# Graph attention on eight cores: bias into the features, a floor row into the sums, and the last chunk ended whole

## Chip, cores, metric

One Trainium2 chip, all 8 cores, each core one graph of the batch; the cores do not talk to each other. The metric is the device time in microseconds of the slowest core.

## The reference

Per graph (1500 nodes, 64 features), H = 4 heads of D = 16:

```python
h = jnp.maximum(_layernorm(x, axis=-1), 0.0)
feats   = einsum('nf,hfo->hno', h, kernel)
scores  = einsum('hnd,hmd->hnm', h @ attention_kernel, h @ attention_kernel_2)
masked  = leaky_relu(adj * scores, 0.2) / sqrt(16) + where(adj == 0, -1e9, 0)
attn    = softmax(masked, axis=-1) * (adj != 0)
out     = x + relu(einsum('hnm,hmo->nho', attn, feats) + bias)
```

Each node has itself as neighbour, so every softmax has at least one term that is not masked. The rows of attn sum to 1: a bias added to every row of feats comes out as the bias once.

## The kernel before

**Tiling.** The 1500 target nodes are 3 chunks of CN = 500 columns, the 1500 source nodes are 12 tiles of P = 125 partitions. A unit u is one (chunk, tile) pair, 36 in all; a unit has two steps i (PAIRS = 2, two heads each), so there are 72 steps. The inputs of tiles 0 to 3 are prepared ahead of step 0, those of tiles 4 to 7 and 8 to 11 ("late", k = 1 and 2) in between the steps: PE_AT puts their matmuls at steps 0, 1, 6, 8 and 10, `("feats", 2)` at step 10.

**A step.** PE makes scores from `self_4k` (first_scores), DVE takes max(., 0) and adds the mask in PSUM (relu_mask, L856 for two adjacent banks at once, L862 twice where they aren't adjacent), PE adds scores from `self_k` on top (second_scores), ACT takes exp into `probs` (L695), and PE sums `probs` against `feats` (sum_half, L1117, eight matmuls of 32 rows by half the columns for every step). PE's order at step i is: second_scores(i), the early items of PE_AT (6, 8 and 10), first_scores(i + 2), the other items of PE_AT, then half a unit's sums of two steps earlier. A feature tile is 32 wide per head: 16 features, a column of ones that makes the denominator, and zeros. PE takes its instructions strictly in that order, so a sum that waits holds back the scores behind it.

**Waits that the change touches.** relu_mask(i) waits for mask_made >= i // 2 + 1. sum_half waits for feats_made at tiles 0, 4 and 8 of the first chunk. ACT reads the features out of PSUM (read_feats, L662) ahead of step 0 and inside steps 1 and 10, between the step's two exps.

**POOL's order, written out by hand (from L611 on).** part_weights (needs w_stacked), rstd_of(1), scale_late(1), part_late(1), masks 0, 1, 2, part_proj(1), rstd_of(2), mask 3, scale_late(2), part_late(2), masks 4 and 5, part_proj(2) (LATE_PROJ_AT = 5), masks 6, 7, 8 and so on with small constants between, and at the end finish(0), finish(1) and finish_half. A mask is made at L537 from `adj_f`. Ahead of part_weights POOL only fills constants.

**SP's queue.** x, the first 500 columns of the adjacency (L412); then it waits for x and for w_stacked; then the rest of adjacency group 0 (L415), groups 1 and 2 (L417), bias_bc (L418, used by the general branch alone), bias_sp (L419), x_sp (L420, the residual for the end). The `spread` DMAs (L431) and groups 3 to 8 (L439) follow.

**The end.** Chunks 0 and 1 are turned by DVE (L868) and ended by POOL in finish(c), beside the steps. The last unit is split in two halves of the columns: scores, relu, exp (L702) and sums of half 0, then of half 1. Both halves' sums lie in one PSUM bank, and PE waits for the turn of half 0 before it sums half 1. DVE turns a half (L873), then den (L883), reciprocal (L886), scale (L889); half 1 is ended by DVE (bias L894, relu and residual L898), half 0 by POOL (L603, L606, L608). ACT stores half 0, SP stores half 1. Between PE's two last sums stand seven matmuls of a range check (L1039, L1041); its result goes through ACT (L678) and PE (L1046) to DVE's flag (L903), on which each engine branches. The general branch isn't taken with these inputs.

Of the kernel before, what the change touches and what calls it, by code (L numbers as in the profile page):

```python
# [20 lines left out]
P = 125  # L21
# [54 lines left out]
def gat_program(nc, x, x_spans, adj_t, adj, w, bias, bias_spans, out):  # L76
# [8 lines left out]
    with ctx:  # L85
# [26 lines left out]
        bias_sp = sb("bias_sp", [128, D], f32)  # L112
# [29 lines left out]
        feats = sb("feats", [P, TILES, H, OC], f32)  # L142
# [4 lines left out]
        probs = sb("probs", [P, RING, 2, CN], f32)  # L147
        turned = sb("turned", [128, CHUNKS, SPANS, OC], f32)
        den = sb("den", [128, CHUNKS, SPANS], f32)
# [84 lines left out]
        den_v = sem("den_v")  # L234
        end_v = [sem("end_v_%d" % half) for half in range(2)]
        den_g = sem("den_g")
        out_v = sem("out_v")
        biased = sem("biased")
# [46 lines left out]
        TURNED_HALVES = (slice(0, HALF), slice(HALF, BANK))  # L285
# [121 lines left out]
        def _(sp):  # L407
# [4 lines left out]
            sp.dma_start(adj_f[:, 0, 0:CN], adj_t[0][:, 0:CN]).then_inc(adj_first, 16)  # L412
            sp.wait_ge(x_loaded[1], 16)
# [4 lines left out]
            sp.dma_start(bias_bc[:, :], bias.to_broadcast([P, H * D])).then_inc(bias_loaded, 16)  # L418
            sp.dma_start(bias_sp[:, :], bias_spans).then_inc(spans_loaded, 16)  # L419
# [46 lines left out]
        def _(pool):  # L466
# [107 lines left out]
            nc.gpsimd.memset(feats[:, :, :, D:D + 1], 1.0).then_inc(zero_made, 1)  # L574

            def finish(c):
# [3 lines left out]
                nc.gpsimd.tensor_scalar(den[:, c, :], turned[:, c, :, D], TINY, None, ALU.max).then_inc(den_g, 1)  # L580
                pool.wait_ge(den_g, 3 * c + 1)
                pool.wait_ge(minus_made, 1)
                nc.gpsimd.tensor_tensor(rec[:, c, :], den[:, c, :], minus_one[:, :], ALU.pow).then_inc(den_g, 1)  # L583
                pool.wait_ge(den_g, 3 * c + 2)
                nc.gpsimd.tensor_tensor(r, turned[:, c, :, 0:D], rec[:, c, :].unsqueeze(2).to_broadcast([128, SPANS, D]),
                                        ALU.mult).then_inc(den_g, 1)
                if c == 0:
                    pool.wait_ge(spans_loaded, 32)
                pool.wait_ge(den_g, 3 * c + 3)
                nc.gpsimd.tensor_tensor(r, r, bias_sp[:, :].unsqueeze(1).to_broadcast([128, SPANS, D]), ALU.add)\  # L590
                  .then_inc(biased, 1)
                pool.wait_ge(biased, c + 1)
# [3 lines left out]

            def finish_half():

                c, t = ENDS[CHUNKS - 1]
                r = res[:, c, t, :]  # L600
                spans = t.stop - t.start
                pool.wait_ge(end_v[0], 1)
                nc.gpsimd.tensor_tensor(r, r, bias_sp[:, :].unsqueeze(1).to_broadcast([128, spans, D]), ALU.add)\  # L603
                  .then_inc(biased, 1)
                pool.wait_ge(biased, CHUNKS)
                nc.gpsimd.tensor_scalar(r, r, 0.0, None, ALU.max).then_inc(rectified, 1)  # L606
                pool.wait_ge(rectified, CHUNKS)
                nc.gpsimd.tensor_tensor(r, r, x_sp[:, c, t, :], ALU.add).then_inc(finished, 1)  # L608
# [6 lines left out]
            make_mask(1)  # L615
            make_mask(2)
            part_proj(1)
            rstd_of(2)
# [24 lines left out]
            finish_half()  # L643
# [4 lines left out]
        def _(act):  # L648
# [12 lines left out]
            def read_feats(k, bank):  # L661
                nc.scalar.activation(feats[:, JT * k:JT * k + JT, :, 0:D].rearrange("p t h o -> p (t h) o"),  # L662
# [25 lines left out]
            def exps(i):  # L688
# [4 lines left out]
                if i < LAST:  # L693
                    for hh in range(2):
                        nc.scalar.activation(probs[:, i % RING, hh, :], bank_of(("score", i, hh))[0:P, 0:CN], ACT.Exp,  # L695
# [3 lines left out]
                else:  # L699
                    for half, part in enumerate(HALVES):  # L700
                        act.wait_ge(second_s, LAST + 1 + half)
                        nc.scalar.activation(probs[:, i % RING, :, part], score_pair(i, part, half), ACT.Exp,  # L702
# [36 lines left out]
            read_hT(1)  # L739
            for i in range(STEPS):  # L740
# [7 lines left out]
            with act.If(go == 1):  # L748
# [9 lines left out]
                for k in range(1, CHUNKS):  # L758
                    act.wait_ge(g_prep, 2 * CHUNKS + k)
                    nc.scalar.activation(feats[:, JT * k:JT * k + JT, :, 0:D].rearrange("p t h o -> p (t h) o"),  # L760
# [15 lines left out]
        def _(dve):  # L776
# [93 lines left out]
            def turn_half(half):  # L870
                c, t = ENDS[CHUNKS - 1 + half]
                dve.wait_ge(summed, 2 * UNITS - 1 + half)
                nc.vector.transpose(turned[:, c, t, :].rearrange("p b o -> p (b o)"), acc_of(c)[:, TURNED_HALVES[half]])\  # L873
                  .then_inc(acc_turned, 1)

            def end(part, half):

                c, t = ENDS[CHUNKS - 1 + half]
                r, o = res[:, c, t, :], turned[:, c, t, :]
                spans = t.stop - t.start  # L880
                if part == "den":
                    dve.wait_ge(acc_turned, CHUNKS + half)
# [107 lines left out]
        def _(pe):  # L990
# [275 lines left out]
```

## Time and profile before

| | us |
|---|---|
| runs shown | 110.08, 112.08, 111.78 (median 111.78) |
| profiled execution | 110.74 |
| its span, slowest core (core 4) | 109.0 |
| spans of the other seven cores | 106.2 to 107.3 |
| last operation of the kernel's end on core 4 (L898) | ends at 106.87 |

The profiled execution's time stands 1.7 above its span, and 1.0 below the median of the runs.

### The profile page before, as it was taken

How to read it: one execution, taken by the hardware profiler on the slowest of the kernel's cores; microseconds unless marked ns; L12 is line 12 of the kernel's file. 1: busy time of each engine (PE TensorE's matmuls, PEld its weight loads, DVE VectorE, ACT ScalarE, POOL GpSimd, SP SyncE). 2: the span in 40 equal slices, each digit the busy share in tenths (PEclk: the TensorE clock that was granted, in tenths of full speed). 3: DMA queues.
4: the chain of work that ended last, by engine and by line, in shares of the span. 5: the costliest groups of instructions: out<-in, count | busy, mean ns of one | idle time of the engine just before them, and what ended most of it. 6: DMA issues, size and time to landing. Idle time of an engine off the chain costs nothing.

```text
span 109.0 us, 2604 instructions; the slowest of 8 cores (106.2 to 109.0 us)
## 1 busy us (share of the span) xinstructions
PE 99.5 (91%) x938; PEld 34.4 (32%) x938; DVE 95.8 (88%) x118; ACT 88.6 (81%) x174; POOL 61.7 (57%) x103
## 2 busy tenths in 40 slices
PE   5956799999999999999999999999999999999940
PEld 2222525223343333333323333332333333333310
DVE  3698796487779999999999999999999999999282
ACT  0789357669988999999889999999988999999820
POOL 6139926960198942989989999985099300000040
PEclk9999855579999999999999999999999999999998
DMA  3929998544623389985054000000000100000001
GB/s 63 216 61 292 260 288 255 174 99 124 252 53 93 66 276 314 420 276 214 0 173 203 6 0 0 0 6 33 15 3 6 48 0 0 6 0 0 3 0 51
DMA packets 4335, 11.86 MB, mean 109 GB/s; under 512 B 866, under 2 KB 2914, under 8 KB 4322
## 3 DMA queue, kind: packets, MB, share of 16 engines
q1 hardware_dynamic: 3858, 11.40, 32.9%
q10 hardware_dynamic: 464, 0.30, 1.5%
q8 instruction: 7, 0.11, 0.4%
q14 instruction: 6, 0.05, 0.2%
HBM read 10.27 MB, written 0.39 MB: 98 GB/s over the span
## 4 chain that ended last, share of the span: by engine, by line
PE 76%; DVE 7%; ACT 6%; issue 3%; POOL 3%; ACTq 2%; DVEq 0%
PE ring_ps L1067 38%; PE ring_ps L1117 35%; ACT probs L695 3%; ACT L717 1%; ACTq L715 1%; DVE ring_ps L856 1%; ACTq L713 1%; POOL rstd L481 1%; PE ring_ps L1026 1%; DVE turned L873 1%; PE ring_ps L1016 1%; POOL mask L537 1%; DVE centred L789 1%; DVE normed_twice L815 1%; POOL parted L503 1%
## 5 line engine op out<-in xcount | busy, mean ns | idle before, releaser
L695 ACT ACTIVATE probs<-ring_ps 125x500 f32<-125x500 f32 x142 | 75.9, 585 | 7.7 <-PE ring_ps L1067 4.2
L856 DVE SCALAR_TENSOR_TENSOR ring_ps<-ring_ps,mask 125x1000 f32<-125x1000 f32 x62 | 70.8, 1202 | 4.5 <-PE ring_ps L1067 3.9
L1117 PE MATMUL ring_ps<-probs,feats 125*32 125x256 f32 (+1 forms) x576 | 46.2, 393 | 0.4 <-DVE turned L873 0.2
L1067 PE MATMUL ring_ps<-self_k,other_k 64*125 64x500 f16 (+1 forms) x146 | 31.8, 434 | 0.2 <-DVE ring_ps L856 0.2
L1067 PE MATMUL ring_ps<-self_4k,other_k 64*125 64x500 f16 (+1 forms) x146 | 29.2, 390 | 1.2 <-DVE self_4k L829 0.8
L537 POOL TENSOR_SCALAR mask<-adj_f 125x500 bf16<-125x500 f32 x36 | 21.3, 611 | 4.4 <-DMA adj_f<-adj_t 3.7
L1117 PEld LDWEIGHTS ring_ps<-probs,feats 125*32 125x32 f32 x576 | 11.5, 108 | 25.7 <-issue 15.0
L1067 PEld LDWEIGHTS ring_ps<-self_k,other_k 64*125 64x125 f16 x146 | 9.9, 132 | 29.9 <-DVE ring_ps L856 22.1
L1067 PEld LDWEIGHTS ring_ps<-self_4k,other_k 64*125 64x125 f16 x146 | 11.6, 137 | 3.3 <-ACT probs L695 1.5
L862 DVE SCALAR_TENSOR_TENSOR ring_ps<-ring_ps,mask 125x500 f32<-125x500 f32 x18 | 11.4, 681 | 0.8 <-PE ring_ps L1067 0.8
L603 POOL TENSOR_TENSOR res<-res,bias_sp 128x128 f32<-128x128 f32 x1 | 0.5, 453 | 19.4 <-DVE res L889 19.4
L567 POOL TENSOR_TENSOR norm_sq<-clipped 128x500 bf16<-128x500 f16 x6 | 6.1, 1019 | 0.5
L518 POOL TENSOR_SCALAR high<-proj_sb 128x500 f16<-128x500 f32 x2 | 1.2, 608 | 8.9 <-ACT proj_sb L672 8.9
L583 POOL TENSOR_TENSOR rec<-den,minus_one 128x16 f32<-128x16 f32 x2 | 5.9, 2932 | 0.2
L1125 PE MATMUL ring_ps<-warm 128*128 128x512 bf16 x10 | 4.4, 632 | 1.2 <-DVE warm L906 1.2
L717 ACT ACT_TABLE_LOAD x1 | 1.3, 1283 | 3.3 <-issue 3.3
L564 POOL TENSOR_SCALAR clipped<-high 128x500 f16<-128x500 f16 x6 | 3.6, 602 | 0.5
L486 POOL TENSOR_SCALAR w_kept<-w_sb 128x192 f32<-128x192 f32 x1 | 0.9, 894 | 4.1 <-DMA w_sb<-w 4.1
L662 ACT ACTIVATE feats<-ring_ps 125x256 f32<-125x256 f32 x3 | 1.2, 384 | 2.3 <-PE ring_ps L1024 1.7
L580 POOL TENSOR_SCALAR den<-turned 128x16 f32<-128x16 f32 x2 | 0.5, 258 | 3.9 <-DVE turned L868 3.8
L873 DVE STREAM_TRANSPOSE turned<-ring_ps 128x256 f32<-128x256 f32 x2 | 0.9, 450 | 1.8 <-PE ring_ps L1117 1.8
L1125 PEld LDWEIGHTS ring_ps<-warm 128*128 128x128 bf16 x10 | 1.3, 143 | 3.4 <-issue 2.2
(103 smaller groups left out, 68.6 us busy)
## 6 DMA issues: line engine op xcount, KB each, us to landing
adj_f<-adj_t SPq DMA_DIRECT2D x8, 1000.0 KB, 7.9
adj_f<-adj_t SPq DMA_DIRECT2D x1, 750.0 KB, 4.5
x_sp<-x_spans SPq DMA_DIRECT2D x1, 384.0 KB, 11.6
x_sb<-x SPq DMA_DIRECT2D x1, 256.0 KB, 3.1
out<-res SPq DMA_DIRECT2D x2, 128.0 KB, 1.7
adj_f<-adj_t SPq DMA_DIRECT2D x1, 250.0 KB, 5.0
other_k<-high SPq DMA_DIRECT2D x4, 62.5 KB, 2.5
other_k<-low SPq DMA_DIRECT2D x4, 62.5 KB, 2.2
```

Of the source, the lines that this page charges most:

```text
L537: nc.gpsimd.tensor_scalar(mask[:, u, :], adj_f[0:P, g % ADJ_RING, CN * m:CN * m + CN], -1.0, MASK, ALU.add, ALU.mult).then_inc(mask_made, 1)
L564: nc.gpsimd.tensor_scalar(clipped[:, :], high[:, n, :], CLIP, -CLIP, ALU.min, ALU.max)\
L567: nc.gpsimd.tensor_tensor(norm_sq[:, n, :], clipped[:, :], clipped[:, :], ALU.mult)\
L583: nc.gpsimd.tensor_tensor(rec[:, c, :], den[:, c, :], minus_one[:, :], ALU.pow).then_inc(den_g, 1)
L695: nc.scalar.activation(probs[:, i % RING, hh, :], bank_of(("score", i, hh))[0:P, 0:CN], ACT.Exp, scale=EXP_SCALE).then_inc(exp_made, 1)
L717: nc.scalar.activation(primed[:, :], eps[0:1, :], ACT.Sqrt).then_inc(table_primed, 1)
L856: ins = nc.vector.scalar_tensor_tensor(both, both, 0.0, mask[:, i // PAIRS, :].unsqueeze(1).to_broadcast([P, 2, CN]), ALU.max, ALU.add)
L862: ins = nc.vector.scalar_tensor_tensor(one, one, 0.0, mask[:, i // PAIRS, :], ALU.max, ALU.add)
L873: nc.vector.transpose(turned[:, c, t, :].rearrange("p b o -> p (b o)"), acc_of(c)[:, TURNED_HALVES[half]])\
L1067: ins = mm(bank_of(("score", i, 2 * half + hh))[0:P, part], other_k[rows(hh), m // JT, pr, tile(m % JT)], moving[rows(hh), c, pr, part], s ...
L1117: ins = mm(acc_of(c)[32 * h:32 * h + OC, part], feats[:, m, h, :], probs[:, (PAIRS * u + pr) % RING, hh, part], start=m == 0 and half == 0 ...
L1125: mm(acc_of(n % CHUNKS), warm[:, 0:128], warm[:, :], start=True, stop=True)
```

## The change

- SP: bias_bc is loaded before the wait for x and w_stacked. bias_sp is gone. In its place a DMA brings the bias into row 125 of tile 0 of `feats` (64 floats, four pieces of 16), behind adjacency groups 0 to 2.
- `feats` and `probs` get a 126th partition. POOL fills partitions 96 to 125 of two slots of `probs` with TINY. Tile 0 of each chunk is summed over 126 rows: the 126th adds TINY to the denominator and TINY times the bias to the numerator.
- POOL: add_bias(k) adds the bias in place to four tiles of `feats`, after ACT has read them; it stands after mask 1 (k = 0), after part_proj(1) (k = 1), after part_proj(2) and before mask 6 (k = 2). sum_half waits for feats_biased instead of feats_made, and in every chunk's first unit for row_loaded.
- finish(c) loses den and bias. finish_half is gone.
- The last chunk: PE sums half 1 without waiting for a turn, the range check's matmuls come after it; DVE turns the whole chunk, and finish_last ends it by a reciprocal, one (max with 0, times reciprocal), and one add of x. Both stores wait for that.
- The `warm` tile of the first matmuls is filled with 1.0 instead of 0.0.

```diff
             sp.dma_start(adj_f[:, 0, 0:CN], adj_t[0][:, 0:CN]).then_inc(adj_first, 16)
+            sp.dma_start(bias_bc[:, :], bias.to_broadcast([P, H * D])).then_inc(bias_loaded, 16)
             sp.wait_ge(x_loaded[1], 16)
             sp.wait_ge(w_stacked, 32)
...
-            sp.dma_start(bias_bc[:, :], bias.to_broadcast([P, H * D])).then_inc(bias_loaded, 16)
-            sp.dma_start(bias_sp[:, :], bias_spans).then_inc(spans_loaded, 16)
+            sp.dma_start(feats[P:P + 1, 0, :, 0:D], bias.rearrange("o (h d) -> o h d", d=D)).then_inc(row_loaded, 16)
             sp.dma_start(x_sp[:, :, :, :].rearrange("p c b d -> p (c b d)"), x_spans).then_inc(spans_loaded, 16)
...
+            def add_bias(k):
+                pool.wait_ge(feats_made, k + 1)
+                pool.wait_ge(bias_loaded, 16)
+                f = feats[0:P, JT * k:JT * k + JT, :, 0:D]
+                by_head = bias_bc[:, :].rearrange("p (h d) -> p h d", d=D)
+                nc.gpsimd.tensor_tensor(f, f, by_head.unsqueeze(1).to_broadcast([P, JT, H, D]), ALU.add)\
+                  .then_inc(feats_biased, 1)
...
+            pool.wait_ge(zero_made, 2)
+            nc.gpsimd.memset(probs[96:P + 1, 0:PAIRS, :, :], TINY).then_inc(tiny_made, 1)
...
             make_mask(1)
+            add_bias(0)
             make_mask(2)
             part_proj(1)
+            add_bias(1)
...
                 if u == LATE_PROJ_AT:
                     part_proj(2)
+                    add_bias(2)
...
-            act.wait_ge(finished, CHUNKS)
+            act.wait_ge(out_v, 1)
             store(act, len(ENDS) - 2)
...
+            def finish_last():
+                c = CHUNKS - 1
+                r, o = res[:, c, :, :], turned[:, c, :, :]
+                dve.wait_ge(acc_turned, CHUNKS)
+                nc.vector.reciprocal(rec[:, c, :], o[:, :, D]).then_inc(rec_v, 1)
+                dve.wait_ge(rec_v, 1)
+                nc.vector.scalar_tensor_tensor(r, o[:, :, 0:D], 0.0, rec[:, c, :].unsqueeze(2)
+                                               .to_broadcast([128, SPANS, D]), ALU.max, ALU.mult).then_inc(scaled_v, 1)
+                dve.wait_ge(scaled_v, 1)
+                dve.wait_ge(spans_loaded, 16)
+                nc.vector.tensor_tensor(r, r, x_sp[:, c, :, :], ALU.add).then_inc(out_v, 1)
...
-            nc.vector.memset(warm[:, :], 0.0).then_inc(warm_made, 1)
+            nc.vector.memset(warm[:, :], 1.0).then_inc(warm_made, 1)
...
-            for half in range(2):
-                turn_half(half)
-                end("den", half)
-                end("rec", half)
-                end("scale", half)
-            end("bias", 1)
-            end("relu", 1)
+            turn(CHUNKS - 1)
+            finish_last()
...
-                    if half == 1:
-                        pe.wait_ge(acc_turned, CHUNKS)
...
-                        pe.wait_ge(feats_made, m // JT + 1)
-                part = HALVES[half]
+                        pe.wait_ge(feats_biased, m // JT + 1)
+                    if u == 0:
+                        pe.wait_ge(row_loaded, 16)
+                part, summed_rows = HALVES[half], slice(0, P + 1 if m == 0 else P)
...
+            sum_half(half // 2, half % 2)
             prepare(("norm",))
-            sum_half(half // 2, half % 2)
             prepare(("top",))
```

## Rows read from the trace of the kernel before

**Rows 1.** Spans and mean granted clock of two cores (the slowest is core 4).
```profile
core 4: 109.0 us, clock 0.949
core 5: 106.3 us, clock 0.997
```

**Rows 2.** Busy time by stretch, core 4: us, PE, PEld, DVE, ACT, POOL, then PEclk.
```profile
12.66:22.90 10.24, 10.07 (x55) 3.97 (x56) 7.32 (x9) 5.99 (x12) 7.10 (x11) 0.50 0.75 221
...
36.00:98.00 62.00, 61.57 (x652) 20.10 (x648) 61.98 (x64) 57.48 (x109) 39.18 (x54) 1.00 0.26 90
```

**Rows 3.** Timeline, core 4, around step 12: start, length, engine, count, idle time before.
```profile
31.46 1.75 POOL L537 TENSOR_SCALAR mask<-adj_f 125x500 bf16<-125x500 f32 x3
...
32.09 0.38 ACT L662 ACTIVATE feats<-ring_ps 125x256 f32<-125x256 f32 x1
...
32.45 6.84 DVE L856 SCALAR_TENSOR_TENSOR ring_ps<-ring_ps,mask 125x1000 f32<-125x1000 f32 x6 [0.68 <-PE ring_ps L1067]
```

**Rows 4.** POOL's add of a bias in finish: min, median, max ns, starts.
```profile
L590 POOL TENSOR_TENSOR res<-res,bias_sp x2: 727/731/735, 72.6 to 82.9; 128x256 f32<-128x256 f32 x2
```

**Rows 5.** Timeline of POOL ahead of the weights, core 4.
```profile
2.05 0.74 POOL L571 MEMSET feats<- 125x768 f32 x1
...
7.13 0.89 POOL L486 TENSOR_SCALAR w_kept<-w_sb 128x192 f32<-128x192 f32 x1 [4.10 <-DMA w_sb<-w]
```

**Rows 6.** Timeline, core 4: POOL's part_late(2), DVE's step 6, PE's hT(2).
```profile
21.97 0.67 POOL L503 TENSOR_TENSOR parted<-normed,parted 125x256 f16<-125x256 f32 x1
...
23.41 2.34 DVE L856 SCALAR_TENSOR_TENSOR ring_ps<-ring_ps,mask 125x1000 f32<-125x1000 f32 x2 [0.46 <-PE ring_ps L1067]
...
25.54 0.38 PE L1005 MATMUL ring_ps<-ident,parted 125*128 125x125 f16 x4
```

**Rows 7.** The issue of bias_sp and its landing from there, core 4, then core 5.
```profile
9.09 0.35 SPq L419 DMA_DIRECT2D bias_sp<-bias_spans  x1
...
DMA to landing us min/median/max: 10.5/10.5/10.5
...
9.38 0.83 SPq L419 DMA_DIRECT2D bias_sp<-bias_spans  x1
...
DMA to landing us min/median/max: 10.9/10.9/10.9
```

**Rows 8.** Timeline of PE: the first sums of core 4, then of core 5.
```profile
19.60 1.08 PE L1117 MATMUL ring_ps<-probs,feats 125*32 125x256 f32 x8
...
18.34 0.64 PE L1117 MATMUL ring_ps<-probs,feats 125*32 125x256 f32 x8 [0.24 <-ACT probs L695]
```

**Rows 9.** Chain that ended last, core 4, its end: start, length, what.
```profile
102.06 0.61 ACT probs L702
...
102.80 0.67 PE ring_ps L1117 x8
...
104.10 0.65 PE ring_ps L1117 x8
...
106.58 0.29 DVE res L898
```

**Rows 10.** Rows of DVE that price the new end: min, median, max ns.
```profile
L868 DVE STREAM_TRANSPOSE turned<-ring_ps x2: 705/705/705, 50.5 to 78.1; 128x512 f32<-128x512 f32 x2
...
L886 DVE RECIPROCAL rec<-den x2: 203/203/203, 104.2 to 105.5; 128x8 f32<-128x8 f32 x2
...
L796 DVE TENSOR_TENSOR squared<-centred x2: 424/435/446, 4.0 to 7.9; 125x256 f32<-125x256 f32 x2
```

**Rows 11.** Timeline, core 4: the range check on ACT.
```profile
103.90 0.68 ACT L678 ACTIVATE excess<-ring_ps,minus_safe 128x500 bf16<-128x500 f32 x1 [0.77 <-PE ring_ps L1041]
```

**Rows 12.** PE on core 4 ahead of the fall of its clock at 12.66.
```profile
10.77 0.37 PE L1136 MATMUL ring_ps<-high,take_off 128*128 128x500 f16 x1 [0.85 <-ACT high L659]
```

**Rows 13.** Chain of core 4: a half unit's sums at the lower and the higher clock.
```profile
19.67 1.01 PE ring_ps L1117 x8
...
62.31 0.57 PE ring_ps L1117 x8
```

More of the change, by code:

```diff
@@ L73, with gat_program @@
               ("hT", 1): 4, ("proj", 1): 7, ("feats", 1): 7}
-def gat_program(nc, x, x_spans, adj_t, adj, w, bias, bias_spans, out):
+def gat_program(nc, x, x_spans, adj_t, adj, w, bias, out):
     import concourse.bass as bass
@@ L233, in gat_program @@
         minus_made = sem("minus_made")
-        den_v = sem("den_v")
-        end_v = [sem("end_v_%d" % half) for half in range(2)]
+        rec_v = sem("rec_v")
+        scaled_v = sem("scaled_v")
         den_g = sem("den_g")
         out_v = sem("out_v")
-        biased = sem("biased")
+        row_loaded = sem("row_loaded")
+        tiny_made = sem("tiny_made")
+        feats_biased = sem("feats_biased")
         rectified = sem("rectified")
@@ L587, in finish @@
                 if c == 0:
[L588 to L592, printed above, removed]
+                    pool.wait_ge(spans_loaded, 16)
+                pool.wait_ge(den_g, 2 * c + 2)
                 nc.gpsimd.tensor_scalar(r, r, 0.0, None, ALU.max).then_inc(rectified, 1)
@@ L595, in finish @@
                 nc.gpsimd.tensor_tensor(r, r, x_sp[:, c, :, :], ALU.add).then_inc(finished, 1)
[L597 to L608, printed above, removed]
             part_weights()
@@ L642, in _ @@
                 finish(c)
-            finish_half()
         @block.scalar
@@ L701, in exps @@
                         act.wait_ge(second_s, LAST + 1 + half)
-                        nc.scalar.activation(probs[:, i % RING, :, part], score_pair(i, part, half), ACT.Exp,
+                        nc.scalar.activation(probs[0:P, i % RING, :, part], score_pair(i, part, half), ACT.Exp,
                                              scale=EXP_SCALE).then_inc(exp_made, 1)
@@ L868, in turn @@
                 nc.vector.transpose(turned[:, c, :, :].rearrange("p b o -> p (b o)"), acc_of(c)).then_inc(acc_turned, 1)
[L870 to L882, printed above, removed]
-                    nc.vector.tensor_scalar(den[:, c, t], o[:, :, D], TINY, None, ALU.max).then_inc(den_v, 1)
-                elif part == "rec":
-                    dve.wait_ge(den_v, 2 * half + 1)
-                    nc.vector.reciprocal(rec[:, c, t], den[:, c, t]).then_inc(den_v, 1)
-                elif part == "scale":
-                    dve.wait_ge(den_v, 2 * half + 2)
-                    nc.vector.tensor_tensor(r, o[:, :, 0:D], rec[:, c, t].unsqueeze(2).to_broadcast([128, spans, D]),
-                                            ALU.mult).then_inc(end_v[half], 1)
-                elif part == "bias":
-                    dve.wait_ge(end_v[half], 1)
-                    dve.wait_ge(spans_loaded, 32)
-                    nc.vector.tensor_tensor(r, r, bias_sp[:, :].unsqueeze(1).to_broadcast([128, spans, D]), ALU.add)\
-                      .then_inc(end_v[half], 1)
-                else:
-                    dve.wait_ge(end_v[half], 2)
-                    nc.vector.scalar_tensor_tensor(r, r, 0.0, x_sp[:, c, t, :], ALU.max, ALU.add).then_inc(out_v, 1)
@@ L1112, in sum_half @@
                     if m % JT == 0 and c == 0:
-                        pe.wait_ge(feats_made, m // JT + 1)
-                part = HALVES[half]
+                        pe.wait_ge(feats_biased, m // JT + 1)
+                    if u == 0:
+                        pe.wait_ge(row_loaded, 16)
+                part, summed_rows = HALVES[half], slice(0, P + 1 if m == 0 else P)
                 for h in range(H):
                     pr, hh = divmod(h, 2)
-                    ins = mm(acc_of(c)[32 * h:32 * h + OC, part], feats[:, m, h, :],
-                             probs[:, (PAIRS * u + pr) % RING, hh, part], start=m == 0 and half == 0,
+                    ins = mm(acc_of(c)[32 * h:32 * h + OC, part], feats[summed_rows, m, h, :],
+                             probs[summed_rows, (PAIRS * u + pr) % RING, hh, part], start=m == 0 and half == 0,
                              stop=m == TILES - 1, skip_group_check=True)
@@ L1183, in _ @@
                     ins.then_inc(g_prep, 1)
-                for k in range(1, CHUNKS):
-                    pe.wait_ge(g_read, 2 * CHUNKS + k - 1)
+                for k in range(CHUNKS):
+                    pe.wait_ge(g_read, 2 * CHUNKS + k)
                     for j in range(JT):
@@ L1254 @@
             "bias": np.ascontiguousarray(bias),
-            "bias_spans": np.repeat(bias.reshape(H, D), OC, axis=0),
         })
```

29 lines of the change are left out of this document (13 added, 16 removed).

## The prediction

> **What bounds the kernel now.** I read the spans first, because the metric is the slowest core. Core 4 takes 109.0 and core 5 takes 106.3 [rows 1]. The table by stretch shows why: from 12.66 to 22.90 core 4's granted clock was 0.50, the lower of its two levels (1.2 GHz), and full (2.4 GHz) afterwards [rows 2]. The other cores fell for a shorter time or not at all. So there are some 2 us between core 4 and the rest, and a loss on the others in the first 20 us need not show in the metric.
>
> The same table tells what a delay is worth. From 36 to 98 DVE is busy 61.98 of 62.00 us and PE 61.57 [rows 2]. Two engines are saturated for the whole middle, at 1.13 us a step, so whatever DVE loses ahead of that stretch is not caught up: a delay there goes to the end in full. A gain counts only in the last few microseconds, which the chain shows as a single file: exp, sums, turn, and sums and turn again, then DVE's operations up to 106.87 [rows 9].
>
> **Change 1, the end: about -0.94 us.** Before, the last sums begin at 104.10, because they wait for the first half's turn, and DVE's last operation ends at 106.58 + 0.29 = 106.87 [rows 9]. After, the sums of half 1 wait only for the second exp. The first exp ended at 102.67 and the second, somewhat shorter, 0.46 later at 103.13 [rows 9]. The sums of half 0 began at 102.80; eight such matmuls are issued in 0.57 [rows 9, 13]. Half 1 therefore starts at 103.37 and ends 0.62 later, at 103.99. Then DVE: it starts the turn of 512 columns at 104.05, 0.705 long, to 104.76; 0.04 between dependent operations; a reciprocal of 16 columns, for which I take the 0.203 of 8 columns, to 105.00; max-and-multiply over 256 elements a partition, 0.43 by the row of equal size, 105.04 to 105.47; the add of x, the same, 105.50 to 105.93 [rows 10]. That is 106.87 - 105.93 = 0.94 less. If a two-input operation over 256 elements costs what POOL's does, 0.73 [rows 4], the gain shrinks by 0.6 to 0.34; if each costs no more than 0.29, the price of 128 elements [rows 9], it grows to 1.2. I take the row of DVE itself.
>
> What was hidden beside it: the range check's seven matmuls now come after the sums, 0.57 later. ACT's part, 103.90 to 104.67 with its read-out, moves to 104.5 to 105.25 [rows 11] and is still done before 105.93, so ACT is free for its store and the flag isn't late. Both stores now issue together; 64 KB each, no cost that I can see. POOL's finish loses work that hides beside DVE's saturated stretch: zero.
>
> **Change 2, add_bias(2) ahead of mask 6: +1.5 us.** This is the largest term and it isn't on the change's surface. POOL works strictly in order. Before, part_proj(2) ended at about 31.5 on core 4 and masks 6, 7, 8 followed from 31.46, 1.75 for three, so mask 6 was ready at 32.08. DVE's step 12 began at 32.45, and needs mask 6 (mask_made >= 7) [rows 3]. So it had only 0.37 of slack. After, add_bias(2) stands ahead of mask 6 and waits for the features of tiles 8 to 11, which ACT finishes reading at 32.09 + 0.38 = 32.47 [rows 3]: PE makes them at step 10, behind the scores. Then the add, 125 x 256 elements, 0.73 by the row of the same size and kind [rows 4], with 0.05 of waking to 33.25; then mask 6, 0.62 of the 1.75 [rows 3], to 33.9; and step 12 starts at 33.95 instead of 32.45. Behind it on DVE are all steps to 71, and PE's second_scores(12), and ACT's exps; DVE was back to back from 32.45 on. So +1.50 on every core, since the order is the same on each. Bounds: with an add of 0.62 +1.4; if the add took what a 125 x 500 mask does twice over, +2.0; below, if POOL were not in fact held up (the features ready before POOL comes), 0. Nothing else hides it: the masks' lead later on is several us, but this one mask has 0.37.
>
> **Change 3, the first sums wait for the row of the bias: 0 on core 4.** The row's DMA is in the place of bias_sp in SP's queue, behind 2.75 MB of adjacency. bias_sp was issued at 9.09 and landed 10.5 later, at 19.6; on core 5 at 9.38 + 10.9 = 20.3 [rows 7]. The first sums began at 19.60 on core 4 and at 18.34 on core 5 [rows 8]. So on core 5 PE would stand still up to 2.0 us, with the scores behind it, and the same on cores of full clock in general. On core 4, slow by its clock, the sums come as late as the row: 0, at most 0.5. The row issues some 0.6 earlier, but what decides is the data ahead of it; that shortens the wait at best to 1 on core 5. Core 5 would come to 106.3 + 2.0 + 1.5 - 0.94 = 108.9, still under core 4's 109.0 + 0.56 = 109.6. The Trainium skill (DMA: Bandwidth & Descriptors, "Two DMAs through the same engine are not ordered") says that within one queue of one engine descriptors start in order; the landing of bias_sp, 10.5 after its issue for 8 KB, agrees. By a reading in which small transfers go ahead, the row would land in 2 to 3 us and this term would be 0 on all cores.
>
> **Change 4, the rest: 0.** TINY into 2000 elements of 30 partitions: 768 elements took 0.74, so an estimate of 1.9, in POOL's 4.10 of idle time before the weights [rows 5]. If it were three times that it would cost 1.5; I take 0. add_bias(0), 0.73, stands ahead of part_proj(1), for whose input POOL has to wait in any case, and ahead of mask 2, which step 4 needs only long after: 0, and at most its own 0.7 if that cover were gone. add_bias(1), 0.73, pushes mask 3 and part_late(2): on core 4 part_late(2) ended at 22.64, now 23.4, and PE needs it at 25.54; mask 3 stands before it and is needed by 23.41 [rows 6]: 0, on a core of full clock up to 0.1. bias_bc's 31 KB moved ahead of the adjacency is in the way of the weights: 0 to 0.3, I take 0. Ones in place of zeros in `warm`: the same matmuls.
>
> **Sum.** 110.74 (span 109.0 and 1.74 around it) + 1.50 - 0.94 + 0 = 111.30. The median of the runs, 111.78, stands 1.04 above the profiled execution, so in its terms: 112.3, half a per cent slower, which a measurement can't tell from no change (some 2%, 2.2 us).
>
> **Rivals**
>
> A, *the mask is not late*. Then only the end counts: 110.74 - 0.94 = 109.8, in the runs' terms 110.8. For it: over the long stretch POOL is only 39.18 of 62 us busy [rows 2]. Against it: POOL's order and the 0.37. Chance 0.10.
>
> B, *the clock falls again on a core whose PE now waits*. Place: PE's new idle time at 18 to 20 (row) or at 34 to 35 (mask). On core 4 PE had only gaps and short matmuls, 0.37 with 0.85 idle before it, ahead of the fall at 12.66 [rows 2, 12]. At the lower clock a half unit's sums take 1.01 instead of 0.57 [rows 13], and PE, saturated, needs 2.0 a step instead of 1.13. A stretch of 10.24 at this level, as core 4 had, then loses 10.24 x (1 - 1.13/2.0) = 4.5. Core 5 with both waits: 108.9 + 4.5 + 1.74 = 115.1, in the runs' terms 116.2, or 3.9% slower. It decides from a stretch of about 7 us upwards (3 us lost on a core that stands level with core 4). Against it: between 23 and 36 core 4's PE also had to wait for others several times, the 0.68 of DVE is one of these places [rows 3], and its clock stayed full to the end. The Trainium skill (TensorE: Matmul & The Clock Gate, "What's actually happening") has activity release a throttle that is the default; by that rule the new idle time speaks for B, and core 4's own fall agrees. Chance 0.14.
>
> C, *the row holds the slowest core too*, since it lands later, or since the slowest core is then one whose sums come early. At worst that is the 2.0 of core 5, 113.3 (114.3 in the runs' terms), in the middle 1.0, 112.3 (113.3). For it: on core 4 the two moments, 19.6 and 19.60, stand side by side. Chance 0.10.
>
> Forecast: 0.66; with its own spread of the add and of the end, 111.0 to 113.6 in the runs' terms. From these: faster by over 2% 0.04 (A together with a lucky run), slower by over 2% 0.18 (B, and part of C), within 0.78. The range reaches down to A and up to C: 110.5 to 114.3; B lies outside.
>
> **What would show it.** In the profile after: on every core DVE idle some 1.5 us longer before step 12, released by POOL's mask, and add_bias's third instance starting right after the third read of the features. PE idle before its first sums, 1 to 2 us on cores of full clock, ended by the DMA into feats. From the last exp's end to DVE's last operation 2.8 instead of 3.75. Wrong would be: step 12's wait missing or well under 1 us; the slowest core one that was held by the row; a second stretch at the lower clock.

## The result, and the profile after

The kernel after took 113.31 us (median of 4 runs, 113.03 to 113.87), the one before 111.38 (median of 4, 110.08 to 112.08): ratio 1.0238, interval 1.0171 to 1.0306. It is slower, by 1.7 to 3.1%. Some executions of either kernel are slower as a whole, with a lower clock on half of the chip: the ratios and intervals go by the others alone, the times in us are medians of all, and a kernel without an interval had too few of the others. The profiled execution took 113.87, the slowest core again core 4, at 112.1 us instead of 109.0 [rows 1]. In plain medians the loss is 1.9 us. Measured again later (e12 below), the same kernel after took 113.18 and the kernel before 112.02, without an interval: the sign is the same, the size is known no better than that.

The forecast was 112.3, half a per cent slower and not to be told from no change, in a range of 110.5 to 114.3.

The spans of all cores after:

```profile
core 0: 110.1 us, clock 0.947
core 1: 110.3 us, clock 0.950
core 2: 110.0 us, clock 0.983
core 3: 107.8 us, clock 0.980
core 4: 112.1 us, clock 0.937
core 5: 108.9 us, clock 0.964
core 6: 111.2 us, clock 0.969
core 7: 107.9 us, clock 0.981
```

Every core's mean clock is below 0.985; before, core 5 had 0.997 [rows 1]. By the trace's record of the clock three cores had a stretch at the lower level (1.2 GHz) before (0, 4 and 6), all eight after, and on core 4 it lasted 13.7 us instead of 10.2. That is one execution of each, and this differs from execution to execution. The mean clock of every core is known for all of them: a mean under 0.955, which in the profiles goes with 10 us or more at the lower level, was found on 170 of 496 cores in 62 executions of the kernel before and on 31 of 64 in 8 of the kernel after, so the difference is there, but smaller than three against eight.

The timeline of POOL and DVE on core 4 around step 12, which answers to [rows 3]:

```profile
32.79 1.14 POOL L521 TENSOR_TENSOR low<-proj_sb,high 128x500 f16<-128x500 f32 x1
34.98 0.73 POOL L529 TENSOR_TENSOR feats<-feats,bias_bc 125x256 f32<-125x256 f32 x1 [1.05 <-ACT feats L656]
35.67 1.75 POOL L544 TENSOR_SCALAR mask<-adj_f 125x500 bf16<-125x500 f32 x3
...
36.38 2.31 DVE L851 SCALAR_TENSOR_TENSOR ring_ps<-ring_ps,mask 125x1000 f32<-125x1000 f32 x2 [2.19 <-POOL mask L544]
```

POOL stands idle for 1.05 us until ACT has read the features, adds the bias in 0.73, and only then makes mask 6. DVE waits 2.19 for it instead of the 0.68 that it waited for PE: 1.51 more. The idle time before step 12 is 2.19 on all eight cores.

PE's first sums, on core 4 and then on core 6 (before: 19.60 and 18.34 on cores 4 and 5 [rows 8]):

```profile
21.26 1.08 PE L1090 MATMUL ring_ps<-probs,feats 126*32 126x256 f32 x8 [1.39 <-DMA feats<-bias]
...
20.03 1.08 PE L1090 MATMUL ring_ps<-probs,feats 126*32 126x256 f32 x8 [1.93 <-DMA feats<-bias]
```

The row of the bias holds PE back, on cores 2, 4 and 6, the slowest among them. SP's issues on core 4 show one reason, the adjacency goes out later; the first of these stood at 7.13 before:

```profile
7.97 0.36 SPq L415 DMA_DIRECT2D adj_f<-adj_t  x1
8.37 0.90 SPq L417 DMA_DIRECT2D adj_f<-adj_t  x2
9.32 1.16 SPq L418 DMA_DIRECT2D feats<-bias  x1
```

The end, as the chain that ended last on core 4 (compare [rows 9]):

```profile
105.79 0.61 ACT probs L696
106.40 0.14 issue
106.53 1.08 PE ring_ps L1090 x16
107.62 0.02 issue
107.64 0.73 DVE turned L863
108.37 0.02 issue
108.39 0.27 DVE rec L870
108.66 0.02 issue
108.68 0.44 DVE res L872
109.12 0.02 issue
109.14 0.43 DVE res L876
```

DVE's new end is the turn, the reciprocal, the max-and-multiply and the add. From the start of the first of the last two exps to DVE's last end it is 109.57 - 105.79 = 3.78, before 106.87 - 102.06 = 4.81 [rows 9]: 1.03 less. But from there to the span's end it is 2.57 instead of 2.14. Summed up along core 4: 0.2 later at step 4, +1.4 for the row before step 5, +0.8 to step 10 from the longer stretch at the lower clock, +1.5 for mask 6, -0.2 over the steps to the last exp, -1.0 and +0.4 at the end, 3.1 in all.

### The profile page after: what moved, and what is told of

It reads as the page before. It is cut to its first block, busy times and chain, and to the rows that moved or that the text cites. A ratio compares the mean times of both kernels' runs of the same rounds, so it can differ in the third digit from the quotient of the medians.

```text
span 112.1 us, 2600 instructions; the slowest of 8 cores (107.8 to 112.1 us)
## 1 busy us (share of the span) xinstructions
PE 100.3 (89%) x938; PEld 34.3 (31%) x938; DVE 94.5 (84%) x112; ACT 88.6 (79%) x174; POOL 61.7 (55%) x100
## 4 chain that ended last, share of the span: by engine, by line
PE 68%; DMA 15%; ACT 4%; issue 3%; DVE 3%; ACTq 2%; POOL 1%; SPq 1%; DVEq 0%
PE ring_ps L1040 33%; PE ring_ps L1090 33%; DMA feats<-bias 11%; DMA w_sb<-w 5%; ACT probs L689 3%; DVE ring_ps L851 1%; ACTq L707 1%; SPq L417 1%; POOL feats L529 1%; DVE turned L863 1%; ACTq L709 1%; ACT probs L696 1%; POOL mask L544 1%; DVE res L872 0%; DVE res L876 0%
## 5 line engine op out<-in xcount | busy, mean ns | idle before, releaser
L1090 PE MATMUL ring_ps<-probs,feats 125*32 125x256 f32 (+3 forms) x576 | 46.4, 396 | 1.6 <-DMA feats<-bias 1.4
L1090 PEld LDWEIGHTS ring_ps<-probs,feats 125*32 125x32 f32 (+1 forms) x576 | 11.6, 109 | 27.0 <-issue 15.1
L591 POOL TENSOR_TENSOR rec<-turned,minus_one 128x16 f32<-128x16 f32 x2 | 5.9, 2937 | 7.4 <-DVE turned L863 7.4
L863 DVE STREAM_TRANSPOSE turned<-ring_ps 128x512 f32<-128x512 f32 x3 | 2.1, 708 | 2.2 <-PE ring_ps L1090 2.2
L529 POOL TENSOR_TENSOR feats<-feats,bias_bc 125x256 f32<-125x256 f32 x3 | 2.2, 730 | 1.0 <-ACT feats L656 1.0
L521 POOL TENSOR_TENSOR low<-proj_sb,high 128x500 f16<-128x500 f32 x2 | 2.3, 1138 | 0.2
L985 PE MATMUL ring_ps<-hT,w_sb 64*128 64x500 f32 x8 | 1.9, 602 | 0.3 <-ACT hT L646 0.3
## 6 DMA issues: line engine op xcount, KB each, us to landing
x_sp<-x_spans SPq DMA_DIRECT2D x1, 384.0 KB, 11.5
```

The costliest lines, as they stand in the source:

```text
L529: nc.gpsimd.tensor_tensor(f, f, by_head.unsqueeze(1).to_broadcast([P, JT, H, D]), ALU.add)\
L591: nc.gpsimd.tensor_tensor(rec[:, c, :], turned[:, c, :, D], minus_one[:, :], ALU.pow).then_inc(den_g, 1)
L863: nc.vector.transpose(turned[:, c, :, :].rearrange("p b o -> p (b o)"), acc_of(c)).then_inc(acc_turned, 1)
L1090: ins = mm(acc_of(c)[32 * h:32 * h + OC, part], feats[summed_rows, m, h, :], probs[summed_rows, (PAIRS * u + pr) % RING, hh, part], start= ...
```

## The experiments

Each kernel was measured beside runs of the kernel before on the same chip. The kernel after stood beside e10, e11 and e12 only (e12 is that kernel), so a difference between the 113.31 above and e1, e2, e3 or e5 is good to about half a us only: the kernel before had medians of 111.38 to 112.02 beside them.

| kernel | us | before beside it | ratio (interval) |
|---|---|---|---|
| e1, third add behind mask 8 | 112.05 | 111.45 | 1.0033 (0.9972 to 1.0094) |
| e2, row early | 112.52 | 111.45 | none |
| e3, both | 111.31 | 111.45 | 0.9990 (0.9945 to 1.0035) |
| e5, bias and row behind the weights | 113.97 | 111.45 | 1.0212 (1.0085 to 1.0339) |
| e7, e3 with one store | 111.39 | 111.57 | none |
| e8, e3 with the end in halves | 111.28 | 111.57 | 1.0040 (0.9993 to 1.0087) |
| e9, e3 with the bias between the waits | 111.48 | 111.57 | 0.9981 (0.9923 to 1.0039) |
| e6, e3 with the warm tile as words | 111.11 | 111.57 | 0.9955 (0.9900 to 1.0010) |
| e10, e3 with four fill matmuls | 113.27 | 112.02 | none |
| e11, e9, e6 and the fill | 111.92 | 112.02 | none |
| e12, the kernel after again | 113.18 | 112.02 | none |
| e13, e11 with four warm matmuls fewer | 108.35 | 111.83 | 0.9763 (0.9680 to 0.9846) |

**e1_add_later: is it the mask?**

```diff
                 if u == LATE_PROJ_AT:
                     part_proj(2)
-                    add_bias(2)
                 if u == 8:
                     make_plain_ones()
                     make_limit()
+                    add_bias(2)
```

> Kernel after, with one edit: add_bias(2) stands behind mask 8 and its constants instead of ahead of mask 6. Theory (the third add holds mask 6 and with it DVE's step 12, 1.5 us on every core, nothing hides it): DVE's idle time before step 12 goes from 2.19 back to 0.68 on every core, and the time falls by 1.5 us against the kernel after, to about 111.8 (ratio to before about 1.004). Rival (the lost time is in the waits for the bias row and in the clock, the mask's wait would have been made good later): the wait goes but the time stays within 0.5 us of 113.3.

The wait was gone on all eight cores. The timelines of POOL on its slowest core and of DVE on another:

```profile
31.66 1.14 POOL L521 TENSOR_TENSOR low<-proj_sb,high 128x500 f16<-128x500 f32 x1
32.77 1.76 POOL L544 TENSOR_SCALAR mask<-adj_f 125x500 bf16<-125x500 f32 x3
...
35.33 0.73 POOL L529 TENSOR_TENSOR feats<-feats,bias_bc 125x256 f32<-125x256 f32 x1
...
29.97 4.59 DVE L851 SCALAR_TENSOR_TENSOR ring_ps<-ring_ps,mask 125x1000 f32<-125x1000 f32 x4 [0.68 <-PE ring_ps L1040]
```

Mask 6 follows part_proj(2) at once, and DVE's idle time is 0.68 again. The time is 1.3 us below the kernel after in medians, and by the two ratios against the kernel before (1.0238 and 1.0033) some 2%, or 2.3 us; the 1.5 of the trace lies between. The theory holds: the loss was not made good anywhere later.

**e2_row_early: is it the row?**

```diff
             sp.dma_start(bias_bc[:, :], bias.to_broadcast([P, H * D])).then_inc(bias_loaded, 16)
+            sp.dma_start(feats[P:P + 1, 0, :, 0:D], ...).then_inc(row_loaded, 16)
             sp.wait_ge(x_loaded[1], 16)
...
-            sp.dma_start(feats[P:P + 1, 0, :, 0:D], ...).then_inc(row_loaded, 16)
```

> Kernel after, with one edit: the bias row's DMA is issued right behind bias_bc, ahead of the adjacency's groups. Theory (the row lands late behind 2.75 MB and stops PE before its first sums on cores whose sums come early or whose adjacency comes late): the row lands by about 8 us, no core's first sums wait for it, the largest of these waits, 1.4 to 1.9 us before, is gone, and the slowest core loses 1 to 1.5 us: 111.8 to 112.5. Rival (the slowest core is set by its clock, the row's wait only fills time that the clock takes anyway): 113.0 to 113.5.

The row had landed by 7.4 to 8.9 on every core, no first sum waited for it, and the median was 112.52, 0.8 below the kernel after. That is at the theory's edge. A slowest core remains that is set by its clock: in the profile five cores fell for 10 us, and the slowest of them took 110.4. So the row's wait is worth less than its 1.4 to 1.9 us, by how much two separate medians don't tell well.

**e3_both** has both edits.

> Kernel after with both edits: add_bias(2) behind mask 8, the row's DMA right behind bias_bc. Theory (the two waits add up): 113.3 - 1.5 - 1.0 to 1.4 = 110.4 to 110.8, which is the kernel before less the 0.6 that the new end gains. Rival (something else in the change costs too, such as the weights that land 0.9 us later behind bias_bc): 111.0 to 112.

111.31, ratio 0.9990: in the rival's range, above the theory's. Of the loss of the change against the kernel before nothing is left, and of the gain of its end nothing is seen either, though the interval (down to 0.9945) just allows its 0.6 us. The two edits give 2.0 us together, 1.3 and 0.8 alone, so they add up as far as medians tell. What else costs was not isolated. The record names two candidates: POOL could start on the weights (w_kept) only at 7.8 to 8.8, and 37 of 80 cores had a mean clock under 0.955, where the kernel before has 170 of 496.

**e5_bias_after_w: what does bias_bc do ahead of the weights?**

```diff
             sp.wait_ge(w_stacked, 32)
+            sp.dma_start(bias_bc[:, :], bias.to_broadcast([P, H * D])).then_inc(bias_loaded, 16)
+            sp.dma_start(feats[P:P + 1, 0, :, 0:D], ...).then_inc(row_loaded, 16)
             sp.dma_start(adj_f[:, 0, CN:], adj_t[0][:, CN:]).then_inc(adj_loaded[0], 16)
```

> As e3_both, but bias_bc and the row are issued behind the wait for the weights, ahead of the adjacency's groups. Theory (bias_bc's packets ahead of the wait delay the weights from 7.1 to 8.0 us, but POOL and SP hide most of it): POOL's w_kept starts at 7.0 to 7.2 again instead of 7.8 to 8.2, DVE's step 0 starts within 0.3 us of that of e3_both, and the time is within 0.5 us of e3_both. Rival (the late weights and the late adjacency cost 0.5 to 1 us or bring the lower clock): 0.5 to 1 us below e3_both, and fewer cores with a stretch at the lower clock.

Its first part held: w_kept started at 7.0 to 7.5 on all cores, against 7.8 to 8.8 in e3 and 6.9 to 7.3 in the kernel before, so it is bias_bc ahead of the weights that makes them late. The rest of the theory fell, and the rival with it: 2.7 us above e3. POOL on core 3:

```profile
12.44 0.74 POOL L544 TENSOR_SCALAR mask<-adj_f 125x500 bf16<-125x500 f32 x1
20.43 0.61 POOL L544 TENSOR_SCALAR mask<-adj_f 125x500 bf16<-125x500 f32 x1 [7.25 <-DMA adj_f<-adj_t]
21.01 0.73 POOL L529 TENSOR_TENSOR feats<-feats,bias_bc 125x256 f32<-125x256 f32 x1
21.70 0.61 POOL L544 TENSOR_SCALAR mask<-adj_f 125x500 bf16<-125x500 f32 x1
```

POOL waited 7.25 us for the rest of group 0, which landed 11.8 us after its issue at 8.6; before, on core 4, mask 1 followed mask 0 at once. By core group 0 landed 6.1 to 12.1 us after its issue, in the kernel before 4.2 to 6.8. With two small transfers, 31 KB and 256 bytes, issued directly ahead of them, the adjacency's groups were late. Why they cost so much more than their bytes was not tried.

**e7_one_store and e8_halves: the new end.** e7 has ENDS without halves, so that SP alone stores the last chunk. e8 has the old order of the end (halves, PE waiting for the first turn, the range check between the two sums), but still without den and bias:

```diff
+                    if half == 1:
+                        pe.wait_ge(acc_turned, CHUNKS)
...
-            turn(CHUNKS - 1)
-            finish_last()
+            turn_half(0)
+            end_half(0)
+            turn_half(1)
+            end_half(1)
```

> e3_both with the last chunk stored by one DMA of SP (128 KB) instead of two of 64 KB by ACT and SP at the same moment. Disputed: from the end of DVE's last operation to the end of the span the kernel before has 2.14 us and the kernel after 2.57. Theory (two stores that start together, one of them issued by ACT behind its wait, land later than one issued at once): 2.1 to 2.3 us, the time 0.3 below e3_both. Rival (what counts is that 128 KB instead of 64 KB are written after the last operation, by one DMA or by two): 2.5 to 2.7 us, the time as e3_both.

With one store the end of the span came 2.24 to 2.55 us by core behind DVE's last operation, as with two (2.24 to 2.57 in the kernel after, by core), and the time was that of e3. So it isn't the pair of issuers. What is left is that both halves are written after the last operation, and e8 agrees, where one of them goes early.

> e3_both with the end in halves again, without den and bias: PE waits for the first turn, DVE turns, inverts and scales each half and adds x to the second, POOL adds x to the first, ACT stores the first early. By the rows of before, from the last exp's end to DVE's last operation 3.74 - 0.21 (den) - 0.55 (bias) = 2.98 against 2.71 of the kernel after, and 2.14 instead of 2.57 behind it. Theory (most of the gain of the end comes from the two operations removed, the whole turn gives 0.3 and the joint store takes 0.4 back): the sum of both stretches is 5.1 against 5.3, so the time is as e3_both or 0.15 below. Rival (the whole turn is the gain): 0.3 to 0.9 above e3_both.

From the last exp's end to DVE's last 2.98 or 2.99, and from there 2.16 to 2.20, on every core: 5.15 to 5.19 together, where the kernel after has 2.71 and 2.24 to 2.57, 4.95 to 5.28. The ratios, 1.0040 here and 0.9990 in e3, have intervals that overlap and can't part the theory from the rival's 0.3 us; the traces do. DVE's end of e8 on core 0:

```profile
105.83 0.45 DVE L873 STREAM_TRANSPOSE turned<-ring_ps 128x256 f32<-128x256 f32 x1 [0.26 <-PE ring_ps L1106]
106.31 0.20 DVE L881 RECIPROCAL rec<-turned 128x8 f32<-128x8 f32 x1
106.55 0.29 DVE L883 SCALAR_TENSOR_TENSOR res<-turned,rec 128x128 f32<-128x128 f32 x1
106.88 0.29 DVE L888 TENSOR_TENSOR res<-res,x_sp 128x128 f32<-128x128 f32 x1
```

The kernel before had 3.75 where e8 has 2.98, and 2.13 to 2.16 behind it. So the bias and the floor folded into the sums are the gain of the end (0.76 us); turning the chunk whole is worth nothing that shows, as the later store takes back what it gives.

**e9_bias_after_x and e6_warm_words: the first 8 us.** e9 issues bias_bc and the row between SP's wait for x and its wait for the weights. e6 is

```diff
-            nc.vector.memset(warm[:, :], 1.0).then_inc(warm_made, 1)
+            nc.vector.memset(warm[:, :].bitcast(f32), 1.0019378662109375).then_inc(warm_made, 1)
```

> e3_both with bias_bc and the row issued between SP's wait for x and its wait for the weights. Theory (bias_bc's transfer in front of the last weights delays them by 0.9 us, and the adjacency's issue with them; behind x it runs while SP waits anyway): w_kept starts at 7.1 to 7.5 instead of 7.8 to 8.2, the adjacency's groups issue as early, and the time is 0.2 to 0.4 below e3_both. Rival (any small transfer in front of the adjacency costs, as behind the wait for the weights): groups 0 to 2 land 3 us or more later and the time is 1 us or more above e3_both.

w_kept started at 7.1 to 7.8, not at 7.1 to 7.5, and the time is that of e3. Inconclusive as to time; the delay of the weights is smaller, not gone.

> e3_both with the ones of the warm tile written as 256 words of 32 bits instead of 512 values of 16 bits, the same bits. The fill took 0.27 us in the kernel before and 0.48 after, and PE's first matmul began at 1.25 and 1.51. Theory (this start is hidden, since PE's next work waits for the normed tile at 6.5 to 6.6): PE starts at 1.25 to 1.30, the time as e3_both within 0.3 us, and about as many cores with a stretch at the lower clock. Rival (the later start decides when the clock first rises and with that which cores fall back): fewer such cores, the time 0.5 to 1 us lower.

PE began at 1.25 again. Six of eight cores had a stretch at the lower clock, as in e3, where it was six too; the median is 0.2 lower, which the intervals don't part. As far as this shows, the start is hidden.

**e10_fill and e11: the clock.**

```diff
+FILL = (2, 2)
...
+            for n in range(FILL[0]):
+                mm(acc_of(0), warm[:, 0:128], warm[:, :], start=True, stop=True)
             pe.wait_ge(take_off_made, 1)
...
+            for n in range(FILL[1]):
+                mm(acc_of(0), warm[:, 0:128], warm[:, :], start=True, stop=True)
             first_scores(0)
```

> e3_both with four more matmuls on the warm tile in two places where PE stands idle: two behind the early projections (idle 0.85 us in the kernel before) and two behind the one that takes the low part off (idle 0.6 to 0.8). Theory (PE's idle time ahead of 12 to 15 us lets the clock fall on most cores, and the slowest core is one that fell for 10 us and lost some 2.5 us by it): fewer cores with a stretch at the lower clock, the slowest core at 106 to 107.5 instead of 108.5 to 109, the time 109 to 110, ratio 0.98 to 0.99. Rival (these gaps aren't what the clock goes by, and at the lower clock the extra matmuls are in the way): as many such cores, the time as e3_both or up to 0.5 above.

> All that helped, together: add_bias(2) behind mask 8, bias_bc and the row between SP's two waits, the warm tile filled as words, and the four matmuls of e10_fill. Theory: the gain of e10_fill and 0.2 to 0.3 us from the earlier weights, 108.7 to 109.8, faster than the kernel before and the kernel after. Rival (without an effect on the clock): 110.8 to 111.3, ratio 0.993 to 0.998.

The clock did what the theory said: in the profiled execution of e10 three cores fell, for 3.4 to 6.8 us, in that of e11 four, each for 3.4, none for 10. Over all executions 3 of 48 cores of e10 and 2 of 32 of e11 had a mean clock under 0.955, in e3 37 of 80. On core 4 of e10, which did not fall, DVE's last operation ended at 103.12, 3.7 us sooner than on core 4 of the kernel before, which fell for 10; on the slowest core of each the gain is smaller, 105.75 in e10 against 106.78 in e3. Yet the times were 113.27 and 111.92. The wait table of SP on core 4 of e10 (line, releaser, us in all, times, longest) shows where it went, in SP's wait for PE at the very end:

```profile
SPq L86 <- PEq L86: 3.7, 1, 3.7
```

and of e3, where the same wait is 0.3:

```profile
SPq L85 <- PEq L85: 0.3, 1, 0.3
```

In the trace PE's last branch, the one on the flag, took 4.4 us on core 4 in e10 and 4.0 in e11 (3.8 to 4.4 by core), and 0.41 to 0.42 on every core of all the others. The traces of these two kernels have 1985 records of PE instead of 1977. Nothing in either expectation foresaw this.

**e12_after_again**

> The kernel after, unchanged, beside the others on one chip, to see how much of the waits for the row and of the clock differs from profile to profile. Theory (mask's wait 1.5 us on every core in every profile; the row's wait 0 to 2 us, differing by core): step 12 idle 2.19 on all eight cores, the row's wait over 1 us on one to three cores, the time 113.0 to 113.8. Rival (the first profile was an unlucky one): 112.0 to 112.5, no wait for the row over 0.5 us.

Between the two: the mask's wait was 2.18 or 2.19 on all eight cores again, the row's 0.3 to 1.0 us on four cores and on none over one, and the time 113.18. The row's wait differs by core and by execution, the mask's does not. The row's issue and the first sums of core 4:

```profile
9.80 0.75 SPq L418 DMA_DIRECT2D feats<-bias  x1
...
21.29 1.08 PE L1090 MATMUL ring_ps<-probs,feats 126*32 126x256 f32 x8
```

Here the row went out half a us later than in the first profile (9.32) and its last part landed at 19.0 instead of 21.1, and PE did not wait. So the wait does not follow from the time of the issue alone.

**e13_fill_same_count**

```diff
-WARM, WARM_HT = 10, 2
+WARM, WARM_HT = 6, 2
```

> e11_after_x_words_fill with 6 instead of 10 matmuls in the first warming, so that PE's program is as long as in e3_both (1977 records instead of 1985). In e10_fill and e11 the clock fell for no core for 10 us, but PE's last branch took 4.0 to 4.4 us instead of 0.42 and held the end of the span back by 2.9. Theory (the branch misses its fetched target because PE's program has grown by 8 instructions, and nothing else in those kernels is at fault): the branch takes 0.42 us again, 2.2 to 2.5 from DVE's last operation to the end, no core falls for 10 us, slowest core 106 to 107.5, time 108.5 to 109.5, ratio 0.97 to 0.985. Rival 1 (the miss has another cause): 4 us again, 111 to 112. Rival 2 (with the shorter warming the clock rises late or falls as before): branch 0.42, slowest core 108 to 109, time 110.5 to 111.3.

108.35 us, ratio 0.9763 (0.9680 to 0.9846): faster than the kernel before, by 1.5 to 3.2%, and some 5 us below the kernel after, which was not measured beside it. None of its 48 cores, over all executions, had a mean clock under 0.955; the lowest was 0.973. All cores of the profiled execution:

```profile
core 0: 106.4 us, clock 0.994
core 1: 105.9 us, clock 0.973
core 2: 106.1 us, clock 0.999
core 3: 106.7 us, clock 0.990
core 4: 106.3 us, clock 1.000
core 5: 105.8 us, clock 0.984
core 6: 106.7 us, clock 0.993
core 7: 106.6 us, clock 0.993
```

and PE on core 4 of it:

```profile
1.25 2.74 PE L1099 MATMUL ring_ps<-warm 128*128 128x512 bf16 x6 [1.25 <-DVE warm L885]
6.73 1.07 PE L976 MATMUL ring_ps<-ident,normed_twice 125*128 125x125 f32 x4 [2.74 <-DVE normed_twice L811]
7.59 1.06 PE L1103 MATMUL ring_ps<-warm 128*128 128x512 bf16 x2
8.58 3.61 PE L986 MATMUL ring_ps<-hT,w_sb 64*128 64x500 f32 x8
12.12 0.60 PE L1109 MATMUL ring_ps<-warm 128*128 128x512 bf16 x2
```

PE's branch took 0.42 again, so its long time went with the length of the program. The early projections took 3.61 us instead of 1.95, at the lower clock: on six cores it rose for the first time at 10 to 13 us, and then stayed up until PE's work was over. On the other two it fell once, for 3.4 us, before 11.5. The two effects (shorter warming, four fills) weren't separated. e10 shows that the fills alone take nearly all the long falls away. That the shorter warming would do so without them is an open rival: in the kernel before, which has no fills, the four cores whose clock rose only at 9.9 to 10.2 us (1, 3, 5 and 7) never fell in the stretch of the steps. The trade is this: the early projections take 1.7 us more, DVE's last operation on this core ends at 103.99 instead of 103.12 in e10, and no core's clock falls between 8.1 us and the end of PE's work.

## Why the prediction came out as it did

**The mask (+1.5): right.** The size, the place and the step came out as computed, 1.51 on every core, and e1 took it away again: 1.3 us in medians.

**The end (-0.94): right for DVE, wrong behind it.** DVE's last operation came 1.03 nearer to the exps (the sums took 1.08 where the forecast had 1.19), but "Both stores now issue together; 64 KB each, no cost that I can see" missed 0.1 to 0.4 us: the kernel before had stored half of the chunk before the last operation ended. Net -0.6 on core 4.

**The row (0 on core 4): failed.** It was 1.39 on core 4. The mechanism stood in the prediction, with up to 2.0 on core 5 (which did not wait in this execution), but core 4 was taken to be safe because two moments, 19.6 and 19.60, lay side by side. They came apart: the sums were ready at 19.87, the row let them go at 21.26. One term of that was mis-sized, "bias_bc's 31 KB moved ahead of the adjacency is in the way of the weights: 0 to 0.3, I take 0". POOL started on the weights at 8.06 on core 4 instead of 7.13, and 0.6 to 1.2 later on the other cores; SP waits for them before it issues the adjacency, and the row stands behind the adjacency. So the row was issued at 9.32, 0.2 later than bias_sp had been and not 0.6 earlier as forecast, and the adjacency ahead of it 0.8 later. That is about half of the 1.5 us by which the row landed later than bias_sp. The other half is the transfer itself, whose time differs by core and execution: the row landed 9.0 to 11.8 us after its issue, on core 4 11.8 in this profile and 9.2 in e12. What sets that stays open. That is rival C, which the prediction gave 0.10 for "it lands later"; its middle price, 1.0, was near.

**The clock (left out of the forecast, rival B at 0.14): a part of it came.** Not a second fall in the middle, but longer or later stretches at the lower clock in the first 26 us, on all eight cores. On cores 2 and 6 the clock fell at 20.91 and 19.20, just after or while PE stood still for 1.7 and 1.9 us for the row. e1, which keeps the late row, has two more such cores: 3 and 6, with 1.65 and 2.15 us, fell at 20.53 and 20.85. Core 6 of it, with the busy times and the clock (0.50) of the stretch that follows:

```profile
20.85 1.08 PE L1090 MATMUL ring_ps<-probs,feats 126*32 126x256 f32 x8 [2.15 <-DMA feats<-bias]
...
20.85:24.26 3.41, 3.41 (x22) 0.98 (x24) 1.21 (x1) 1.07 (x2) 3.33 (x6) 0.50 0.59 160
```

Where the row is early (e2, e3) no core's clock falls after 16 us, and in e12, where no core waited over 1.0 for it, neither. In e5 PE stood still at this place for late masks instead, 1.7 to 4.5 us on seven cores, and all seven fell between 19.3 and 21.5. Over all profiles of this case that is eleven cores whose clock was up and whose PE stood still for over 1.6 us between 17 and 23 us, and eleven falls; no other core fell after 16.3. At another place it need not be so: core 2 of e10 stood still for 1.62 us from 13.6 on and did not fall. The fall at 34 to 35 us, behind the mask's wait, did not come on any core. The Trainium skill (TensorE: Matmul & The Clock Gate, "What's actually happening") says that the clock's share is set by how busy PE has been; by that rule filled gaps keep it up, and e10, e11 and e13 agree, with no fall of 10 us on the 24 cores of their profiles, where idle places of PE had been filled.

**The sum.** Forecast in the profiled execution's own terms 111.30, measured 113.87: 2.6 more, of which the row 1.4, the stores 0.4, and the lower clock with the later start the rest. In medians it is 112.3 against 113.31, only 1.0 more, and that is luck: the profiled execution of the kernel before stood 1.04 below the median that the forecast went by, that of the kernel after 0.56 above its own. In the profiled execution's terms the range ends at 113.3, and 113.87 lies above it. In the runs' terms the time lay in the range. The direction was right; that it could not be told from no change was not, since the interval lies above 1.017, while whether it is over 2% stays open. The likeliest case, with 0 for the row, was not what happened.

## What to carry to other kernels

An engine that executes a list written by hand gives its slack to the tightest entry: look not at how idle it is on the whole but at what stands directly behind the new wait, and when that is needed. Before moving a small transfer forward, look at what waits for the transfers that it goes past, and at what is issued only after that wait. When the slowest core is the one that lost its clock, look at PE's idle places in the preparation first: filling them, together with a shorter warming, took e13 3.0 us below e3 (in medians, each measured apart), more than the whole change had cost. How much of that is the filling is not shown, since in e10 and e11 the long branch hid it.

## What was not expected of the hardware

- Eight more records in PE's program (1985 instead of 1977) made its last branch take 3.8 to 4.4 us instead of 0.42, and the span some 2.9 us longer; with 1977 again, and with the 1978 of e8, it was 0.42. The Trainium skill (Runtime: NRT & Kernel Launch, "Instruction fetch mechanics") says that a taken branch whose target lies outside the pages at hand waits for a fetch; the trace of e10 fits it, with a 16 KB packet of the instruction queue from 105.6 to 107.1 us on core 4, inside the branch (104.1 to 108.5). But e3 has such a packet too, from 105.3 to 106.2 on core 4, 0.7 us after its branch had ended, and whose instructions these were neither trace tells, so the cause stays argued; only its tie to the program's length is shown.
- A clock that rises late was cheaper than one that rises early and falls: cores of e13 whose clock came up only at 10 to 13 us ended at 106.1 to 106.7, those of e3 that fell for 10 us at 108.3 to 109.2, and the two of e3 that rose at 5.3 to 5.6 and never fell at 105.5.
- 31 KB and 256 bytes issued directly ahead of the adjacency made its first group land 6.1 to 12.1 us after its issue in e5; in the kernel before it was 4.2 to 6.8, and in e3, where the same two go out 5 us sooner, 4.2 to 6.7.
- Ones written into the 16-bit warm tile took 0.48 us where zeros had taken 0.27, and 0.27 again as 32-bit words. The kernel after can't go back to zeros: the last 12 columns of each sums' bank keep what the warm matmuls left, and they are now divided by without a floor.
